# Graph network layer 2: five tiles summed by adding gathers, ten count blocks loaded one stage earlier

## The chip, the cores and the metric

One core of a Trainium2 chip runs the whole program: TensorE (PE), VectorE (DVE), ScalarE (ACT), GpSimd (POOL), and SyncE (SP), which here only issues transfers. The metric is the device time of one execution in microseconds (us). The program before was timed three times: 2546.88, 2551.85 and 2559.0 us, median 2551.85 us.

## The reference

Four graph layers over 3125 nodes and 53,125 edges (25,000 random edges in both directions, and one loop per node), each followed by x + layer(x) and a layer norm. Only the second layer is changed:

```
def _L1_gnn_ref(x, src, dst, W_conv, b_conv, W1, b1, W2, b2):
    h = x * rsqrt(out_deg)[:, None]
    h = h @ W_conv                                  # 256 -> 128
    m = segment_sum(h[src], dst, num_segments=N)    # sum over the incoming edges
    h = m * rsqrt(in_deg)[:, None] + b_conv
    h = relu(h)
    h = relu(h @ W1.T + b1)
    return h @ W2.T + b2
```

The other layers are a weighted sum with two products (first), mean, maximum, minimum and deviation over the edges (third, called PNA in the code), and a weighted sum with one product (fourth).

## The kernel before

**Nodes and tiles.** The 3125 nodes are padded to 3200, that is 25 tiles of 128. They are ranked by ascending in-degree, so that rank tile 0 holds the nodes of lowest degree. Five tiles make a group (`GT` = 5), five groups the graph (`NG` = 5). On the inputs that the reference draws, the largest degree in rank tiles 0 to 4 is 9, 11, 12, 13 and 13.

**The dense table.** The first stage builds a table `dense` in DRAM: for each pair (destination rank, source node) the summed edge weight and the number of edges, side by side. A segment sum becomes a product with this table. For one group of 640 destinations and one source tile, a block of it is 640 KB.

**First layer's products (lines 848 to 975).** Per group: hidden product, output product, layer norm, store of x1 to DRAM from SP, and the second layer's input h1 (`gcn_input`, in node order, kept on the chip). SP waits for x1 of a group, stores it, waits for the store.

**Second layer (lines 1024 to 1208).** SP loads the 125 blocks (5 groups of 25) into a ring of five buffers, `wt3`; a buffer is loaded again when PE has used its block. PE runs, per block, two products with 320 columns each (four PE instructions in the profile), which sum into two banks. Between the blocks of group g, at fixed block numbers, it runs the steps of group g-1: `first_product` before block 1, `second_product` before 3, `turn_x2` before 11 and 12, `pna_products(g, i)` before 13, 15, 17, 19 and 21. After block 24 it runs `scales`, whose result ACT copies (line 1145) before DVE can read the sum (line 1191) and set the banks free for the next group. After the last group these steps run with no blocks between them.

POOL first loads ten small weights, then gathers 25 tiles of x1 in rank order (line 1044) into `big_a`; DVE's loop starts when these have landed. Then POOL waits for the results of `pna_products` and scatters them to DRAM (line 1049).

Of the kernel before, what the change touches and what calls it, by code (L numbers as in the profile page):

```python
# [24 lines left out]
P = 128  # L25
N, E, D = 3125, 53125, 256
# [59 lines left out]
def build(nc, x, xT, src, dst, w, L0_W1, L0_b1, L0_W2, L0_b2, L1_Wc, L1_bc, L1_W1T, L1_b1, L1_W2T, L1_b2,  # L86
          L2_preW, L2_preb, L2_postW, L2_postb, L2_mixW, L2_mixb, L3_W, L3_b, out):
    def dram(name, shape, dt):
        return nc.dram_tensor(name, shape, dt, kind="Internal").ap()
# [7 lines left out]
    p2_dram = dram("p2_dram", (NP + 1, D), F32)  # L97
    x3_dram = dram("x3_dram", (NP + 1, D), F32)

    whole = ExitStack()  # L100
    with whole:
# [25 lines left out]
        plan = sb("plan", [1, 5 * NT + NG + 2 + LT + 2], I32)  # L127
# [4 lines left out]
        low_quads, low_rings = plan[:, 5 * NT + NG + 2:5 * NT + NG + 2 + LT], plan[:, 5 * NT + NG + 2 + LT:]  # L132

        slot_k = sb("slot_k", [P, K])
        tab_edge = sb("tab_edge", [P, NT, K, 2], I32)
# [61 lines left out]
        def gather(to, table, index):  # L197
            return nc.gpsimd.indirect_dma_start(to, None, table, IndirectOffsetOnAxis(ap=index, axis=0))  # L198
# [92 lines left out]
        with nc.Block() as block:  # L291
            @block.sync
            def _(sp):
                sp.dma_start(end_i[:, 0, :], dst).then_inc(ends_in, 16)
                sp.dma_start(end_i[:, 1, :], src).then_inc(w_read, 16)
                sp.dma_start(w_in[:, :], w).then_inc(w_read, 16)
                sp.wait_ge(zero_set, 2)

                sp.dma_start(p2_dram[NP:NP + 1, :], lowrow[:, :]).then_inc(pads_out, 16)
                sp.dma_start(x3_dram[NP:NP + 1, :], zeros[0:1, 0:D]).then_inc(pads_out, 16)  # L300
                sp.wait_ge(pair_ready, 2)
                sp.dma_start(edges.rearrange("(p c) two -> p (c two)", p=P),
                             pairs[:, :, :].rearrange("p c two -> p (c two)")).then_inc(edges_out, 16)
                sp.dma_start(dense[DUMMY:SPARE, :].rearrange("(p c) two -> p (c two)", p=P),
                             zeros[:, 0:2 * NT * K]).then_inc(pads_out, 16)
                for t in range(ZERO_A):
                    sp.dma_start(rows[t], zeros[:, :]).then_inc(zero_out[t // ZG], 16)
                sp.wait_ge(keyt_ready, 1)
                sp.dma_start(keys_dram.rearrange("o (t p) -> (o t) p", p=P), key_t[:, :]).then_inc(key_out, 16)
                sp.wait_ge(key_out, 16)  # L310
                sp.dma_start(key_row[:, :], keys_dram.to_broadcast([P, NP])).then_inc(key_in, 16)
                for t in range(ZERO_A, ZERO_B):
                    sp.dma_start(rows[t], zeros[:, :]).then_inc(zero_out[t // ZG], 16)
                sp.wait_ge(pads_out, 48)
# [177 lines left out]
        with nc.Block() as block:  # L492
# [152 lines left out]
            def _(dve):  # L645
# [12 lines left out]
                s(nc.vector.tensor_scalar(tmp_i, ki, 1, None, ALU.add))  # L658
                s(nc.vector.tensor_scalar(windows, ki, WINDOW - 1, None, ALU.add))
# [7 lines left out]
                s(nc.vector.tensor_scalar(tmp_i, tmp_i, 1, HALF, ALU.max, ALU.min))  # L667
                s(nc.vector.tensor_scalar(windows, windows, 1, None, ALU.max))
# [61 lines left out]
                for g in range(NG):  # L730
# [13 lines left out]
                    s(nc.vector.tensor_copy(first_src[:, at], work[:, at, 0]))  # L744
                    s(nc.vector.tensor_tensor(again[:, :, :], work[:, at, :], base, ALU.subtract))
# [82 lines left out]
        h1 = maker(late)("h1", [P, NT * HID1])  # L828
        ph = ExitStack()
# [9 lines left out]
        x1t = psb2("x1t", [P, 2, GT * P])  # L839
        w_in2, x_in2, hid_psum, hid_ready, out_psum, y_ready, step2, stored = (sem(n) for n in (  # L840
            "w_in2", "x_in2", "hid_psum", "hid_ready", "out_psum", "y_ready", "step2", "stored"))
        x1_ready, x1_out, t_psum, t_ready, h_psum, h1_ready = (sem(n) for n in (
            "x1_ready", "x1_out", "t_psum", "t_ready", "h_psum", "h1_ready"))
# [4 lines left out]
        with nc.Block() as block:  # L848
            @block.sync
            def _(sp):  # L850
# [6 lines left out]
                             ).then_inc(x_in2, 16)  # L857
                x1_rows = x1_dram.rearrange("(g t p) d -> g p t d", t=GT, p=P)
                sp.sem_inc(stored, 1)
                with sp.Fori(0, NG) as g:  # L860
                    hold(sp, x1_ready, g * GT + GT)
                    sp.dma_start(x1_rows[ds(g, 1), :, :, :].rearrange("o p t d -> p (o t) d"), x1g[:, :, :]
                                 ).then_inc(x1_out, 16)

                    hold(sp, x1_out, g * 16 + 16)
                    sp.sem_inc(stored, 1)
                sp.wait_ge(x_in2, 16)
                sp.wait_ge(x1_out, 16 * NG)

# [117 lines left out]
        wt3 = psb3("wt3", [P, WR, GTP, 2])  # L987
# [10 lines left out]
        x2t = psb3("x2t", [P, 2, GTP])  # L998
        block3_in = [sem(f"block3_in{i}") for i in range(WR)]
# [6 lines left out]
        var4, dev4 = sem("var4"), sem("dev4")  # L1006
        STEP4 = 7
        halves = banks[:, 0:2, 0:HGT]
# [15 lines left out]
        with nc.Block() as block:  # L1024
            @block.sync
            def _(sp):
                sp.sem_inc(block_used, WR)
                load_blocks(sp, wt3, block3_in, block_used, 0, NG)

            @block.gpsimd  # L1030
            def _(pool):
# [15 lines left out]
                for t in range(NT):  # L1047
                    pool.wait_ge(p_ready, t + 2)
                    scatter(p2_dram, node_of_rank[:, t, 0:1], big_a[:, t * D:(t + 1) * D]).then_inc(p_out, 16)
# [3 lines left out]
            def _(pe):  # L1053
# [28 lines left out]
                def turn_x2(g, k):  # L1082
                    pe.wait_ge(x2_ready, g * GT + GT)

                    pe.wait_ge(scale_ready, g + 1)
                    pe.wait_ge(x2t_ready, g * 2 + 1 + k)
                    for i in range(GT):
                        last = nc.tensor.transpose(five[:, i * P:(i + 1) * P],
                                                   big_c[:, g * GW + i * D + k * P:g * GW + i * D + (k + 1) * P], ident[:, :])
                    last.then_inc(x2t_psum, 1)  # L1090

                def pna_products(g, i):
# [10 lines left out]
                    for k in range(2):  # L1103
# [4 lines left out]

                between = {1: lambda g: first_product(g), 3: lambda g: second_product(g),
                           11: lambda g: turn_x2(g, 0), 12: lambda g: turn_x2(g, 1)}  # L1110
                for i in range(GT):
                    between[13 + 2 * i] = lambda g, i=i: pna_products(g, i)
                pe.wait_ge(ones_set, 1)
                for g in range(NG):

                    pe.wait_ge(sum_read, g + 1)
                    for b in range(NT):
                        if g > 0 and b in between:
                            between[b](g - 1)
                        pe.wait_ge(block3_in[b % WR], g * (16 * NT // WR) + 16 * (b // WR + 1))  # L1120
                        for h in range(2):
                            last = nc.tensor.matmul(banks[:, h, 0:HGT], h1[:, b * HID1:(b + 1) * HID1],  # L1122
                                                    wt3[:, b % WR, h * HGT:(h + 1) * HGT, 1],
                                                    start=b == 0, stop=b == NT - 1)
                        last.then_inc(block_used, 1)
                    scales(g)
                    pe.wait_ge(w_in4, 160)
                for b in sorted(between):
                    between[b](NG - 1)

            @block.scalar
            def _(act):
# [8 lines left out]
                with act.Fori(0, NG) as g:  # L1141
# [3 lines left out]
                    nc.scalar.activation(scale_row[:, ds(g * GTP, GTP)], five, ACT.Copy).then_inc(scale_ready, 1)  # L1145
# [10 lines left out]
                    for i in range(GT):  # L1156
                        hold(act, pq_psum, g * GT + (i + 1))

                        nc.scalar.activation(big_a[:, ds(g * GW + i * D, D)], banks[:, 4 + i % 2, 0:D], ACT.Copy  # L1159
# [3 lines left out]
            def _(dve):  # L1163
# [16 lines left out]
                with dve.Fori(0, NG) as g:  # L1180
# [4 lines left out]
                                            in_scale[:, ds(g * GT, GT), None].to_broadcast([P, GT, P]), ALU.mult  # L1185
                                            ).then_inc(diag_ready, 1)

                    hold(dve, block_used, g * NT + (NT + WR))
                    hold(dve, scale_ready, g + 1)

                    nc.vector.tensor_tensor(hmt[:, :].rearrange("p (h n) -> p h n", h=2), halves,
                                            scale_row[:, ds(g * GTP, GTP)].rearrange("p (h n) -> p h n", h=2), ALU.mult
                                            ).then_inc(sum_read, 1)
                    for i in range(GT):
                        hold(dve, out4_psum, g * GT + (i + 1))
                        nc.vector.tensor_tensor(y4[:, i, :], banks[:, 4 + i % 2, 0:D],
                                                big_a[:, ds(g * GW + i * D, D)], ALU.add).then_inc(y4_ready, 1)
                    hold(dve, y4_ready, g * GT + (GT + 2))
                    s(nc.vector.tensor_tensor(y4[:, :, :], y4[:, :, :], b2c[:, None, :].to_broadcast([P, GT, D]), ALU.add))
                    layer_norm(dve, s, lambda i: y4[:, i, :], lambda i: big_c[:, ds(g * GW + i * D, D)],  # L1200
                               lambda i, ins: ins.then_inc(x2_ready, 1), g, var4, dev4)
                    for i in range(GT):
                        hold(dve, pq_psum, g * GT + (i + 1))
                        at = ds(g * GW + i * D, D)
# [635 lines left out]
```

## Time and profile before

| | |
|---|---|
| median of three runs | 2551.85 us (2546.88 to 2559.0) |
| the profiled execution's own time | 2551.26 us |
| its span, first to last instruction | 2549.6 us |
| PE busy | 1777.6 us, 70% |
| DVE busy | 1521.3 us, 60% |
| POOL busy | 1358.9 us, 53% |
| ACT busy | 537.0 us, 21% |
| mean granted clock of PE | 0.934 |

All times within the profile are microseconds from the first instruction. A PE row of `x4` is four instructions run back to back; PEld is the loading of their weights, which overlaps. The bracket at a row's end says how long the engine had been idle and what ended it. The granted clock 1.00 stands for 2.4 GHz, 0.50 for 1.2 GHz.

### The profile page before, as it was taken

The numbers are of one execution on the slowest core, as the hardware profiler recorded it, in microseconds if no ns is written. First come the engines' busy times: TensorE is split into PE (matmuls) and PEld (weight loads), VectorE is DVE, ScalarE is ACT, GpSimd is POOL, SyncE is SP. The second block draws the span as 40 slices with busy tenths as digits, with TensorE's granted clock in tenths as the row PEclk, the third lists the DMA queues.
The fourth block names the chain that finished last, engine by engine and source line by source line (L and its number), as shares of the span: only waits on it lengthen the run. The fifth ranks groups of instructions, "written<-read, shape, count | busy, mean of one in ns | idle before, by whom it ended". The sixth has DMA issues, their size and how long they took to land. (4 is left out here: it accounts for less than half of the span.)

```text
span 2549.6 us, 40630 instructions
## 1 busy us (share of the span) xinstructions
PE 1777.6 (70%) x9108; PEld 1323.5 (52%) x9108; DVE 1521.3 (60%) x2617; ACT 537.0 (21%) x894; POOL 1358.9 (53%) x1508
## 2 busy tenths in 40 slices
PE   4000000699995537857998389999999999949985
PEld 4000000466664326634555277887888888725653
DVE  7767888777774332211222288888888778613462
ACT  0500000122221101210111143444444444400000
POOL 5363778776667740040110176456666656627675
PEclk9999999999997778869999689999999999969988
DMA  4978630477763312059998233223222223249984
GB/s 199 376 268 315 242 120 1 125 217 217 218 205 104 104 52 83 31 169 324 318 318 283 68 106 93 70 77 87 85 84 84 85 79 91 93 142 343 340 262 134
DMA packets 290222, 421.18 MB, mean 165 GB/s; under 512 B 34954, under 2 KB 257623, under 8 KB 283364
## 3 DMA queue, kind: packets, MB, share of 16 engines
q1 hardware_dynamic: 232820, 313.23, 37.1%
q0 software_dynamic: 53632, 103.38, 13.8%
q10 hardware_dynamic: 3696, 3.67, 0.4%
q8 instruction: 36, 0.59, 0.1%
q14 instruction: 38, 0.31, 0.0%
HBM read 323.24 MB, written 97.01 MB: 165 GB/s over the span
## 5 line engine op out<-in xcount | busy, mean ns | idle before, releaser
L198 POOL DMA_INDIRECT big_a<-p_dram,pna_stage x480 | 456.0, 950 | 281.7 <-DVE banks L1467 150.7
L201 POOL DMA_INDIRECT dense<-dense_stage x456 | 473.5, 1038 | 178.7 <-issue 152.3
L618 PE MATMUL banks<-turned_w,xg 128*128 128x320 f32 x1000 | 300.8, 445 | 141.0 <-DVEq L797 121.2
L606 PE MATMUL banks<-ident,wt 128*128 128x128 f32 x625 | 97.8, 295 | 303.4 <-DMA wt<-dense 302.5
L618 PEld LDWEIGHTS banks<-turned_w,xg 128*128 128x128 f32 x1000 | 183.9, 196 | 220.9 <-issue 167.4
L809 DVE TENSOR_TENSOR big_b<-big_b,banks 128x640 f32<-128x640 f32 x250 | 205.4, 821 | 102.3 <-PE banks L618 63.7
L606 PEld LDWEIGHTS banks<-ident,wt 128*128 128x128 f32 x625 | 93.6, 206 | 322.7 <-issue 308.5
L1509 ACT ACTIVATE m<-z 128x512 f32 x238 | 148.0, 630 | 330.0 <-PE banks L1566 269.6
L1650 PE MATMUL banks<-wt,big_b 128*128 128x320 f32 x600 | 183.3, 456 | 39.5 <-DMA wt<-dense 37.8
L1545 PE MATMUL banks<-wpost,aggt 128*128 128x512 f32 x400 | 205.3, 595 | 0.0
L639 ACT ACTIVATE turned_w<-banks 128x640 f32<-128x640 f32 x125 | 86.1, 704 | 537.9 <-PE banks L606 536.3
L1122 PE MATMUL banks<-wt,h 128*128 128x320 f32 x500 | 168.3, 475 | 41.6 <-DMA wt<-dense 32.5
L198 POOL DMA_INDIRECT big_a<-x_dram,low_stage x161 | 154.6, 960 | 66.7 <-issue 43.5
L1462 DVE TENSOR_TENSOR z<-big_a,banks 128x512 f32 x238 | 161.3, 678 | 44.7 <-ACT m L1509 35.4
L1566 PE MATMUL banks<-ident,m 128*128 128x128 f32 x1428 | 182.2, 278 | 1.6 <-ACT m L1509 1.5
L1566 PE MATMUL banks<-ident,sq 128*128 128x128 f32 x1428 | 179.5, 276 | 0.0
L1566 PEld LDWEIGHTS banks<-ident,m 128*128 128x128 f32 x1428 | 171.8, 194 | 2.2 <-issue 2.2
L1566 PEld LDWEIGHTS banks<-ident,sq 128*128 128x128 f32 x1428 | 169.7, 193 | 0.0
L1650 PEld LDWEIGHTS banks<-wt,big_b 128*128 128x128 f32 x600 | 111.3, 191 | 111.1 <-issue 34.7
L1465 DVE TENSOR_TENSOR banks<-big_a,banks 128x512 f32<-128x512 f32 x238 | 163.6, 687 | 0.0
L1467 DVE TENSOR_TENSOR banks<-big_a,banks 128x512 f32<-128x512 f32 x238 | 163.5, 687 | 0.0
L201 POOL DMA_INDIRECT p_dram<-big_a,node_of_rank x25 | 24.0, 962 | 261.6 <-ACT big_a L1159 261.6
(285 smaller groups left out, 2799.3 us busy)
## 6 DMA issues: line engine op xcount, KB each, us to landing
wt<-dense SPq DMA_DIRECT2D x325, 640.0 KB, 9.9
dense<-zeros SPq DMA_DIRECT2D x50, 1600.0 KB, 5.9
big_a<-p_dram,pna_stage POOLq DMA_INDIRECT x480
dense<-dense_stage POOLq DMA_INDIRECT x456
big_b<-in_xT SPq DMA_DIRECT2D x1, 3200.0 KB, 13.7
big_c<-in_x SPq DMA_DIRECT2D x1, 3200.0 KB, 15.4
x_dram<-x1g SPq DMA_DIRECT2D x5, 640.0 KB, 3.2
big_b<-x_dram ACTq DMA_DIRECT2D x5, 640.0 KB, 4.5
```

The source lines that it names most:

```text
L198: return nc.gpsimd.indirect_dma_start(to, None, table, IndirectOffsetOnAxis(ap=index, axis=0))
L201: return nc.gpsimd.indirect_dma_start(table, IndirectOffsetOnAxis(ap=index, axis=0), rows, None, **how)
L606: last = nc.tensor.transpose(flat[:, (q % 2) * 1024 + i * P:(q % 2) * 1024 + (i + 1) * P], wt[:, q, i, :, 0], ident[:, :])
L618: last = nc.tensor.matmul(banks[:, 4 + 2 * h + half, 0:HGT], xg[:, h * P:(h + 1) * P], turned_w[:, q, half * HGT:(half + 1) * HGT], start= ...
L809: nc.vector.tensor_tensor(at, at, banks[:, 4 + 2 * h:6 + 2 * h, 0:HGT], ALU.add).then_inc(agg_done, 1)
L1122: last = nc.tensor.matmul(banks[:, h, 0:HGT], h1[:, b * HID1:(b + 1) * HID1], wt3[:, b % WR, h * HGT:(h + 1) * HGT, 1], start=b == 0, stop ...
L1462: nc.vector.tensor_tensor(z[:, ds(at, 1), :].rearrange("p o (u d) -> p (o u) d", u=2), row, q_at[:, None, :].to_broadcast([P, 2, D]), ALU. ...
L1465: nc.vector.tensor_tensor(mx, row, mx, ALU.max).then_inc(run_done, 1)
L1467: nc.vector.tensor_tensor(mn, row, mn, ALU.min).then_inc(run_done, 1)
L1545: nc.tensor.matmul(banks[:, 6, :], aggt[:, t % 2, c, :], wpost[:, c, 0:2 * D], start=c == 0, stop=c == 7)
L1566: last = nc.tensor.matmul(bank[:, (2 * part + c % 2) * P:(2 * part + c % 2 + 1) * P], data[:, h, c * P:(c + 1) * P], mat if h == 0 and c < ...
L1650: last = nc.tensor.matmul(banks[:, 2 * k + h, 0:HGT], big_b[:, b * D + k * P:b * D + (k + 1) * P], wt6[:, b % WR, h * HGT:(h + 1) * HGT, 0 ...
```

## The change

The second layer's sums over groups 1 to 4 stay products with `dense`. Group 0, the five tiles of lowest degree, is summed otherwise: h1 is also stored to DRAM (`h1_dram`, in node order), and POOL gathers, for each of the five tiles, the row of each node's first edge, and then adds the rows of the further edges with gathers that accumulate into the same tile. There are 2 * few + 1 such rounds of five gathers, with few = (largest degree of tile 4) >> 1; nodes with fewer edges read a row of zeros. Each gather waits for the landing of the one before into the same tile. 25 of the 125 blocks are no longer loaded or multiplied.

The groups' steps run in the order 1, 2, 0, 3, 4 (`turn_of`). The steps of group 1 lie among the blocks of group 2 as before, those of group 2 and then of group 0 both among the blocks of group 3, closer together, and those of group 3 among the blocks of group 4.

The first ten blocks of group 1 are loaded during the first layer's products, five into `wt3` (which is now allocated a stage earlier) and five into `big_d`, which is not in use yet. The loops of ACT, DVE and SP are written out. POOL's scatters stand behind its adding gathers.

```
 # first layer's stage, SP
+for b in range(AHEAD):                       # AHEAD = 10
+    to = wt3[:, b, :, :] if b < WR else ahead[:, b - WR, :, :]
+    sp.dma_start(to..., dense_by_group[1, b]).then_inc(ahead_in, 16)
 sp.sem_inc(stored, 1)
 with sp.Fori(0, NG) as g:
     ...
     hold(sp, x1_out, g * 16 + 16)
     sp.sem_inc(stored, 1)
+    hold(sp, h1_ready, g * GT + (GT + 1))
+    sp.dma_start(h1_rows[ds(g, 1), ...], h1[...]).then_inc(h1_out, 16)
+sp.wait_ge(ahead_in, 16 * AHEAD)
 sp.wait_ge(x1_out, 16 * NG)
+sp.wait_ge(h1_out, 16 * NG)

 # second layer, SP
-load_blocks(sp, wt3, block3_in, block_used, 0, NG)
+for b in range(AHEAD, (NG - 1) * NT):
+    sp.wait_ge(block_used, b - AHEAD + 1 if b < AHEAD + WR else b - WR + 1)
+    sp.dma_start(wt3[:, b % WR, :, :]..., dense_by_group[1 + b // NT, b % NT]).then_inc(block3_in[b % WR], 16)

 # second layer, POOL, behind the 25 gathers of x1
+few = pool.value_load(few_slots, min_val=1, max_val=(K - 1) // 2)
+stage_slot(0, 0)                             # copies the indices of one round
+pool.wait_ge(few_staged, 1)
+for i in range(GT):
+    gather(few_sum[:, i, :], h1_dram, few_stage[:, 0, i:i + 1]).then_inc(few_land[i], 16)
+stage_slot(1, 1)
+with pool.Fori(0, few) as it:
+    for half in range(2):
+        hold(pool, few_staged, it * 2 + (half + 2))
+        for i in range(GT):
+            hold(pool, few_land[i], it * 32 + (16 * half + 16))
+            gather(few_sum[:, i, :], h1_dram, few_stage[:, 1 - half, i:i + 1], compute_op=ALU.add
+                   ).then_inc(few_land[i], 16)
+        stage_slot(bounded(pool, it * 2 + (half + 2), 2, K - 1), half)
+...
+pool.sem_inc(few_ready, 1)

 # second layer, PE
+def turn_few(g):
+    scales(g)
+    pe.wait_ge(scale_ready, g + 1)
+    pe.wait_ge(few_ready, 1)
+    for i in range(GT):
+        last = nc.tensor.transpose(five[:, i * P:(i + 1) * P], few_sum[:, i, :], ident[:, :])
+    last.then_inc(few_psum, 1)
+spread, tight = (1, 3, 11, 12, 13, 15, 17, 19, 21), (1, 2, 6, 7, 8, 9, 10, 11, 12)
+between = [[], steps_of(0, spread), steps_of(1, tight) + [(13, turn_few, 2)]
+           + steps_of(2, (14, 15, 19, 20, 21, 22, 22, 23, 24)), steps_of(3, spread)]
```

In the planning stage DVE gets three small instructions more: two for `few_slots` and one copy of the source indices of group 0 (`few_src`, 128 x 200). SP stores one more row of zeros.

## Rows read from the trace of the kernel before

**Rows 1.** Windows: stretch, length, busy time and instructions by engine, PE clock, DMA share, GB/s

```profile
966.00:1115.00 149.00, 122.03 (x510) 97.81 (x508) 38.62 (x111) 31.45 (x61) 0.20 (x1) 0.86 0.11 38
1115.00:1185.00 70.00, 43.98 (x110) 21.92 (x110) 2.17 (x7) 3.25 (x5) 29.79 (x35) 0.78 1.05 332
1185.00:1440.00 255.00, 223.58 (x760) 139.91 (x760) 63.94 (x169) 29.08 (x54) 24.04 (x25) 0.94 0.82 262
```

**Rows 2.** Timeline around the second layer's first group: start, length, engine, line

```profile
1111.88 1.40 ACT L945 ACTIVATE h<-banks,out_scale 128x128 f32<-128x128 f32 x5 [4.30 <-PE banks L910]
...
1115.25 43.53 SPq L1018 DMA_DIRECT2D wt<-dense  x17
...
1118.45 0.17 DVE L1173 TENSOR_SCALAR amp<-amp 128x25 f32<-128x25 f32 x1
...
1119.85 2.47 PE L1122 MATMUL banks<-wt,h 128*128 128x320 f32 x4 [8.00 <-DMA wt<-dense]
...
1150.33 1.39 PE L1122 MATMUL banks<-wt,h 128*128 128x320 f32 x4 [0.72 <-DMA wt<-dense]
...
1152.97 1.39 PE L1122 MATMUL banks<-wt,h 128*128 128x320 f32 x4 [1.25 <-DMA wt<-dense]
...
1180.83 1.40 PE L1122 MATMUL banks<-wt,h 128*128 128x320 f32 x4 [0.49 <-DMA wt<-dense]
...
1185.51 1.72 PE L1122 MATMUL banks<-wt,h 128*128 128x320 f32 x4 [2.17 <-issue]
```

**Rows 3.** Timeline of the third group, and the starts of the next two

```profile
1240.18 1.77 PE L1122 MATMUL banks<-wt,h 128*128 128x320 f32 x4 [2.15 <-issue]
...
1249.06 0.70 PE L1079 MATMUL banks<-w2t,h2t 128*128 128x256 f32 x2 [0.27 <-DVE y L1196]
...
1249.38 5.45 PEld L1122 LDWEIGHTS banks<-wt,h 128*128 128x128 f32 x20
...
1255.27 1.70 DVE L189 TENSOR_SCALAR big_c<-y,mv,rstd 128x256 f32 x5 [0.20 <-DVE rstd L186]
...
1255.65 1.40 PE L1122 MATMUL banks<-wt,h 128*128 128x320 f32 x4 [0.29 <-DMA wt<-dense]
...
1257.54 1.39 PE L1122 MATMUL banks<-wt,h 128*128 128x320 f32 x4 [0.49 <-DMA wt<-dense]
...
1268.96 0.90 PEld L1101 LDWEIGHTS banks<-wp,x2t 128*128 128x128 f32 x4
...
1273.80 0.90 PEld L1101 LDWEIGHTS banks<-wp,x2t 128*128 128x128 f32 x4
...
1294.25 1.37 PE L1122 MATMUL banks<-wt,h 128*128 128x320 f32 x4 [2.16 <-issue]
...
1348.26 1.36 PE L1122 MATMUL banks<-wt,h 128*128 128x320 f32 x4 [2.16 <-issue]
...
1399.57 0.82 DVE L1191 TENSOR_TENSOR hmt<-banks,scale_row 128x640 f32<-128x640 f32 x1 [5.05 <-ACT scale_row L1145]
```

**Rows 4.** Windows at two starts of PE work, columns as in rows 1

```profile
1240.00:1245.00 5.00, 4.82 (x12) 3.09 (x13) 0.08 (x1) 1.62 (x2) 0.00 (x0) 0.66 1.01 331
...
965.00:971.00 6.00, 5.71 (x11) 3.77 (x12) 0.00 (x0) 0.79 (x1) 0.00 (x0) 0.50 1.09 357
971.00:978.00 7.00, 6.12 (x22) 3.91 (x21) 0.00 (x0) 2.38 (x3) 0.00 (x0) 0.98 0.30 95
```

**Rows 5.** SP's own waits in the first layer's stage: total, times, longest

```profile
SPq L866 <- DMA x_dram<-x1g: 13.3, 5, 2.7
```

**Rows 6.** DMA rate in 40 slices of the stretch from 973 to 997

```profile
GB/s 104 51 0 0 0 0 0 0 0 0 0 0 0 0 0 0 0 0 0 0 0 0 0 0 0 0 14 0 0 27 0 0 0 0 0 0 0 0 0 0
```

**Rows 7.** POOL's gathers by line: count, ns min/median/max, first and last start, landing

```profile
L198 POOL DMA_INDIRECT big_a<-x_dram,node_of_rank x25: 942/946/1037, 1121.4 to 1151.5; - x25
...
L198 POOL DMA_INDIRECT big_a<-x_dram,low_stage x161: 942/946/1889, 2268.4 to 2504.0; - x161
...
DMA to landing us min/median/max: 2.7/5.9/8.7
```

More of the change, by code:

```diff
@@ L97, in build @@
     p2_dram = dram("p2_dram", (NP + 1, D), F32)
+    h1_dram = dram("h1_dram", (NP + 1, HID1), F32)
     x3_dram = dram("x3_dram", (NP + 1, D), F32)
@@ L195, in deviation, with gather @@
             nc.scalar.activation(dev[:, :], mv[:, :, 1], ACT.Sqrt, bias=eps[:, :]).then_inc(std_ready, 1)
-        def gather(to, table, index):
-            return nc.gpsimd.indirect_dma_start(to, None, table, IndirectOffsetOnAxis(ap=index, axis=0))
+        def gather(to, table, index, **how):
+            return nc.gpsimd.indirect_dma_start(to, None, table, IndirectOffsetOnAxis(ap=index, axis=0), **how)
         def scatter(table, index, rows, **how):
@@ L744, in _ @@
                     s(nc.vector.tensor_copy(first_src[:, at], work[:, at, 0]))
+                    if g == 0:
+                        s(nc.vector.tensor_copy(few_src[:, :, :], work[:, at, :]))
                     s(nc.vector.tensor_tensor(again[:, :, :], work[:, at, :], base, ALU.subtract))
@@ L828, in build @@
         h1 = maker(late)("h1", [P, NT * HID1])
+        wt3 = maker(late)("wt3", [P, WR, GTP, 2])
+        ahead = big_d[:, :].rearrange("p (j n two) -> p j n two", j=WR, two=2)
+        AHEAD = 2 * WR
+        dense_by_group = dense[0:NP * NP, :].rearrange("(g i s p n) two -> g s p i (n two)", g=NG, i=GT, s=NT, p=P)
         ph = ExitStack()
@@ L1006, in build @@
         var4, dev4 = sem("var4"), sem("dev4")
+        few_land = [sem(f"few_land{i}") for i in range(GT)]
+        few_staged, few_ready, few_psum = sem("few_staged"), sem("few_ready"), sem("few_psum")
         STEP4 = 7
+        turn_of = [1, 2, 0, 3, 4]
+        place_of = {g: s for s, g in enumerate(turn_of)}
         halves = banks[:, 0:2, 0:HGT]
@@ L1106, in pna_products @@
                     last.then_inc(pq_psum, 1)
[L1109 to L1112, printed above, removed]
+                def turn_few(g):
+                    scales(g)
+                    pe.wait_ge(scale_ready, g + 1)
+                    pe.wait_ge(few_ready, 1)
+                    for i in range(GT):
+                        last = nc.tensor.transpose(five[:, i * P:(i + 1) * P], few_sum[:, i, :], ident[:, :])
+                    last.then_inc(few_psum, 1)
@@ new lines, in steps_of @@
+                def steps_of(g, at):
+                    what = [first_product, second_product, lambda g: turn_x2(g, 0), lambda g: turn_x2(g, 1)]
+                    what += [lambda g, i=i: pna_products(g, i) for i in range(GT)]
+                    return [(b, one, g) for b, one in zip(at, what)]
+                spread, tight = (1, 3, 11, 12, 13, 15, 17, 19, 21), (1, 2, 6, 7, 8, 9, 10, 11, 12)
+                between = [[], steps_of(0, spread), steps_of(1, tight) + [(13, turn_few, 2)]
+                           + steps_of(2, (14, 15, 19, 20, 21, 22, 22, 23, 24)), steps_of(3, spread)]
@@ L1113, in _ @@
                 pe.wait_ge(ones_set, 1)
-                for g in range(NG):
-                    pe.wait_ge(sum_read, g + 1)
+                for n, g in enumerate((1, 2, 3, 4)):
+                    pe.wait_ge(sum_read, 1 if g == 1 else place_of[g - 1] + 2)
                     for b in range(NT):
-                        if g > 0 and b in between:
-                            between[b](g - 1)
-                        pe.wait_ge(block3_in[b % WR], g * (16 * NT // WR) + 16 * (b // WR + 1))
+                        for at, one, s in between[n]:
+                            if at == b:
+                                one(s)
+                        seen_blocks = n * NT + b
+                        rows_of = ahead[:, b - WR, :, :] if WR <= seen_blocks < AHEAD else wt3[:, b % WR, :, :]
+                        if seen_blocks >= AHEAD:
+                            pe.wait_ge(block3_in[b % WR], 16 * ((seen_blocks - AHEAD) // WR + 1))
@@ L1127, in _ @@
                     pe.wait_ge(w_in4, 160)
-                for b in sorted(between):
-                    between[b](NG - 1)
+                for _, one, s in steps_of(4, spread):
+                    one(s)
             @block.scalar
@@ L1139, in _ @@
                 act.sem_inc(x2t_ready, 1)
-                with act.Fori(0, NG) as g:
+                for g in range(NG):
+                    at = turn_of[g]
                     hold(act, scale_psum, g + 1)
                     hold(act, sum_read, g + 1)
-                    nc.scalar.activation(scale_row[:, ds(g * GTP, GTP)], five, ACT.Copy).then_inc(scale_ready, 1)
+                    nc.scalar.activation(scale_row[:, at * GTP:(at + 1) * GTP], five, ACT.Copy).then_inc(scale_ready, 1)
                     hold(act, sum_read, g + 2)
@@ L1179, in _ @@
                 dve.wait_ge(x1rank_in, 16 * NT)
-                with dve.Fori(0, NG) as g:
+                for g in range(NG):
+                    mine = turn_of[g]
                     s = Steps(dve, step4, g * STEP4, (const_step, CONSTS))
```

71 lines of the change are left out of this document (48 added, 23 removed).

## The prediction

> **What bounds the kernel now.** I read the table of windows first, to see which stage the change touches. The stages run one after the other, so a microsecond saved in one is a microsecond saved at the end. The second layer starts at 1115 and ends at about 1440; up to 1185, its first group, DMA carries 332 GB/s and PE is busy 44 of 70 us, and behind that PE is busy 224 of 255 us [rows 1]. So the first group is bound by transfers and the later ones mostly by PE.
>
> The timeline says how. In the first group PE waits for a block each time: blocks come every 2.64 us while POOL's gathers run beside them (1150.33 to 1152.97), and the last one starts at 1180.83; the next group starts at 1185.51 [rows 2]. Blocks with nothing beside them come every 1.89 us (1255.65 to 1257.54) [rows 3], which is 655 KB at 347 GB/s.
>
> A later group takes 54 us: the starts are 1185.51, 1240.18, 1294.25 and 1348.26, and DVE ends the last sum at 1400.39, 52.1 us on [rows 2, 3]. I take it apart. Twenty block instructions load weights in 5.45 us, so a block is 1.09 us of PE; I use 1.07, from the pace of their products [rows 3]. One `pna_products` and two blocks repeat every 4.84 us (1268.96 to 1273.80), so `pna_products` is 2.7 [rows 3]. Then 25 blocks are 26.8, five `pna_products` 13.5, first and second product 1.1 and 3.3, two `turn_x2` 1.5, `scales` 1.4, and the wait for ACT and DVE at the end 2.2 [rows 3]: 49.8 us. The other four are some 1.6 us of waits for blocks (two of them shown, 0.29 and 0.49) and 2.7 us of lower clock: in the five us from 1240 the granted clock averages 0.66, between 1.2 and 2.4 GHz, behind the wait at the group's start [rows 3, 4].
>
> **The change part by part.** The sum is made on the profiled execution, 2551.26 us, of which its span is 2549.6; it lies 0.6 us below the median.
>
> Planning stage: three small DVE instructions. The nearest row is DVE's small one of 0.17 us (line 1173) [rows 2]; three of them 0.5 us if none is hidden, none if all are. I take **+0.5**.
>
> Ten blocks loaded early: behind x's load DMA is all but idle from 973.6 to 997, when the first store of x1 falls due [rows 6]. Ten blocks take 10 * 1.89 = 18.9 us, to about 992. They are hidden; without that gap they would push SP's first store by up to 18.9 us. Four of the five stores of h1 are hidden too: SP otherwise only waits for the next x1. The last is not. ACT ends h1 at 1113.28 [rows 2] and the stage ended there; now SP has to issue 320 KB and wait. A store of twice that size makes SP wait 13.3 / 5 = 2.7 us [rows 5], with 0.4 for the issue **+3.1**. Bounds: 1.5 if half the bytes take half the time, 4 if it starts late.
>
> First group: PE may begin when DVE has released the sum, after line 1173 at 1118.62, while its first block came 1.2 us later [rows 2]. With the 3.1 it begins at 1121.8, on ten blocks that lie there. At the start of the first layer PE ran at 0.50 for six us of unbroken work and then at 0.98 [rows 4]; by that the ten blocks are done by 1136. Block 10 is requested after block 0, at about 1124. From there fifteen blocks (9.8 MB) and the 25 gathers of x1 (3.3 MB) share the DMA engines: 13.1 MB at 347 GB/s are 37.8 us, so the last block lands at about 1164 and PE ends at 1165.2. `scales`, ACT and DVE add 3.5: the next group starts at 1168.7, where it was 1185.5. **Sum -16.8**, the 3.1 included. Bounds: -20 if the small transfers cost less than their bytes, -12 if they cost more. The weights are loaded before, while no block is on its way.
>
> Blocks with the steps of group 1: as before, 54.7, 54.1, 54.0 or 52.1 us [rows 2, 3], but the adding gathers lie beside them. A gather of h1 is 64 KB each 1.25 us, 52 GB/s, which leaves 295 to the blocks: 2.2 us each. Blocks 3 to 12 go at the pace of the DMA, five of them with the ring drained: 5 * 0.33 = 1.6. I take 55.5 us, to 1224.2.
>
> Blocks with the steps of groups 2 and 0: 25 blocks 26.8, ten `pna_products` 27, products 2 * 4.4, four `turn_x2` 3, `turn_few`'s transposes 0.75, two `scales` 2.8, and the end 2.2 give 71.4. To this come waits, since the steps lie closer. From the end of `second_product` (1249.76) to the layer norm's end (1256.97) 7.2 us pass [rows 3]; four blocks lie between now, 4.3, so PE waits 3, twice. `scales` needs DVE's next diagonal, about 1 us late, twice; the copy of its result holds up `turn_few` 1.2 us, and `first_product` waits 1 us for DVE and ACT. That is 10.2, and two starts at the lower clock some 3: **85 us**, to 1309. Bounds 80 and 90. DMA needs 25 * 1.89 = 47 us of these and is not the bound.
>
> Blocks with the steps of group 3: 53 us, to 1362.2, where it was 1400.4. So the three stretches are 193.5 for 215 us: **-21.5**. The steps of group 4 at the end are what they were.
>
> What must hold for that: `few_ready`. The largest degree of tile 4, 13, gives few = 6, thirteen rounds of five gathers, 65 in all. A gather takes POOL 0.95 us and 0.30 lie between two, the 25 of x1 start from 1121.4 to 1151.5 [rows 7]. Five are 6.25 us, with the copy of the indices 6.5. But each gather also waits for the one a round before it. No row shows an accumulating gather. The nearest, gathers of twice the bytes beside block loads, land 2.7, 5.9 and 8.7 us after issue (least, median, most) [rows 7]. With the median the round is bound by issue, with the longest by landing at 9. I take 6.9, nearer the median. The first round starts at 1156.5 and the last gather has landed 12 * 6.9 + 6.3 + 5.9 = 95 us later, at 1251.5. PE asks for it at about 1265 (thirteen blocks, all steps of group 2, `scales` and its copy, 41 us from 1224.2). So there are 13 us of room, up to rounds of 8.0 us. Behind it on POOL stand the scatters of group 1's and 2's results, for which nothing waits before the end of the stage: they catch up at 1.25 us each.
>
> Sum: +0.5 - 16.8 - 21.5 = -37.8, so 2551.3 - 37.8 = 2513.5 for the profiled execution, and **2514 us** beside the median.
>
> **The rivals.** (1) The adding gathers come somewhat late: a round takes 8 to 11 us, because landing bounds it, as the 8.7 us row allows, or because POOL takes longer to issue one that adds. At 9.5 us the last lands at 1156.5 + 12 * 9.5 + 12.2 = 1282.7, PE waits 18 us at `turn_few`, and the time is 2532. Against it speaks the median of 5.9. (2) The other side: an adding gather reads and writes its destination row by row and lands later than 12 us, or holds the DMA engines. The gain of 37.8 is used up when PE waits 38 us, `few_ready` at 1303, rounds of 11.2 us; at 13 us a round the last lands at 1156.5 + 12 * 13 + 16 = 1328.5, PE waits 63.5 and the time is 2577. No row speaks for it, but none shows such a gather. (3) The gathers are in time, but the crowded group of blocks is dearer: each wait also drops the clock, as behind the wait at 1240 [rows 4]. Five waits with 2.7 us each instead of two, and 5 us more of waits for blocks, give 13 us: 2527.
>
> **How the numbers follow.** The forecast has 0.60, the first rival 0.16, the second 0.08, the third 0.16. The predicted time is that of the forecast, 2514. Its own range is 2505 (both low bounds and little lost to the clock) to 2523. The range for 8 in 10 takes in the third and most of the first: **2504 to 2541**. Runs of this kernel differ by 0.5%, 13 us, which is what a measurement can tell from no change: faster means under 2539. That is the forecast and the third rival, and four fifths of the first: 0.87. Within 0.5% 0.06, rounds of 10 to 12 us; slower 0.07, the second.
>
> **What the profile would show.** PE's first block product at about 1121 to 1122, ten without a wait for DMA; the second group of blocks starting near 1169; line 1122's instructions 400, not 500; starts near 1224 and 1309; POOL's 65 gathers ending near 1250, and `turn_few`'s transposes not idle for long before them. The prediction is wrong if these transposes wait for POOL or DMA by tens of us, if a block beside adding gathers takes over 3 us, or if the stretch with two groups' steps takes over 90 us without such a wait.

## The result and the profile after

The median went from 2558.05 us (14 runs, 2546.88 to 2571.93) to 2537.85 us (14 runs, 2526.43 to 2545.73), the two kernels' runs taken side by side. The ratio is 0.9917, 95% interval 0.9895 to 0.9939: 20 us or 0.8% faster, where 37.8 us were forecast. (The kernel before ran 6 us above the median of its first three runs here, so the gain tells more than the time itself.) The profiled execution of the changed kernel took 2545.70 us with a span of 2544.0 us. Its direct comparison with the profiled execution of the kernel before misleads: the first layer's stage began at 972.70 us in it and at 956.76 in the kernel before, and in the ten other executions below between 952.0 and 971.8. So I compare the stretches from there on.

Section 1 of the page of the changed kernel, busy time by engine:

```profile
PE 1748.1 (69%) x9013; PEld 1305.6 (51%) x9013; DVE 1522.2 (60%) x2620; ACT 537.4 (21%) x894; POOL 1477.2 (58%) x1587
```

Its timeline, at the places that answer to [rows 2, 3]: start, duration, engine and line, and in brackets the idle time before with what ended it.

```profile
1125.70 1.40 ACT L967 ACTIVATE h<-banks,out_scale 128x128 f32<-128x128 f32 x5 [4.29 <-PE banks L932]
1127.35 0.38 SPq L885 DMA_DIRECT2D h_dram<-h  x1
...
1135.35 7.44 PE L1195 MATMUL banks<-wt,h 128*128 128x320 f32 x20 [9.68 <-DVEq L1248]
1137.85 50.68 SPq L1056 DMA_DIRECT2D wt<-dense  x21
1142.63 5.81 PE L1195 MATMUL banks<-big_d,h 128*128 128x320 f32 x20
1152.06 1.40 PE L1195 MATMUL banks<-wt,h 128*128 128x320 f32 x4 [1.19 <-DMA wt<-dense]
1154.70 1.39 PE L1195 MATMUL banks<-wt,h 128*128 128x320 f32 x4 [1.25 <-DMA wt<-dense]
...
1182.56 1.39 PE L1195 MATMUL banks<-wt,h 128*128 128x320 f32 x4 [0.70 <-DMA wt<-dense]
1185.84 0.82 DVE L1268 TENSOR_TENSOR hmt<-banks,scale_row 128x640 f32<-128x640 f32 x1 [10.61 <-ACT scale_row L1219]
...
1242.21 0.82 DVE L1268 TENSOR_TENSOR hmt<-banks,scale_row 128x640 f32<-128x640 f32 x1 [5.78 <-ACT scale_row L1219]
...
1256.54 0.76 PE L1144 MATMUL banks<-ident,big_c 128*128 128x128 f32 x5 [2.46 <-DVE big_c L192]
...
1299.76 1.30 PE L1170 MATMUL banks<-ident,few_sum 128*128 128x128 f32 x5 [19.23 <-POOLq L1097]
...
1315.09 0.77 PE L1144 MATMUL banks<-ident,big_c 128*128 128x128 f32 x5 [2.33 <-DVE big_c L192]
...
1340.39 0.82 DVE L1268 TENSOR_TENSOR hmt<-banks,scale_row 128x640 f32<-128x640 f32 x1 [2.27 <-ACT scale_row L1219]
1391.62 0.82 DVE L1268 TENSOR_TENSOR hmt<-banks,scale_row 128x640 f32<-128x640 f32 x1 [4.83 <-ACT scale_row L1219]
...
1435.72 0.51 POOL L1393 MEMSET nothing<- 1x512 bf16 x1 [7.62 <-POOLq L119]
```

The first ten blocks (40 products, from `wt` and `big_d`) run from 1135.35 with no wait for a transfer; behind them PE again waits for blocks, which come every 2.64 us at first (1152.06 to 1154.70). The groups of blocks end with DVE's line 1268, at 1185.84, 1242.21, 1340.39 and 1391.62. Between the second and third of these stands what the forecast did not have: PE is idle 19.23 us before `turn_few`'s transposes (line 1170) until POOL's sequencer gives `few_ready` (line 1097).

The table of windows says the same by engine; its columns are the window, its length, each engine's busy time and instructions, PE's granted clock, DMA's share and GB/s.

```profile
1125.70:1185.80 60.10, 40.15 (x110) 22.33 (x110) 1.95 (x7) 5.12 (x10) 42.83 (x49) 0.80 0.91 281
1185.80:1242.20 56.40, 49.46 (x174) 30.46 (x174) 13.07 (x34) 5.96 (x12) 43.96 (x35) 1.00 1.15 330
1242.20:1340.40 98.20, 71.01 (x253) 45.11 (x253) 26.24 (x69) 11.91 (x22) 59.53 (x49) 0.88 0.78 216
1340.40:1391.60 51.20, 48.38 (x174) 30.78 (x174) 13.04 (x34) 5.96 (x11) 4.84 (x5) 1.00 0.87 279
```

PE is busy 49.5 of 56.4 us in the second window and 48.4 of 51.2 in the fourth; in the third it is idle 27 of 98. The same ends of groups in the kernel before, where the line is 1191, and POOL's first row of the next stage; the fifth end, 1399.57, stands in [rows 3], and the next stage's row of the change is the last of its timeline above.

```profile
1184.58 0.82 DVE L1191 TENSOR_TENSOR hmt<-banks,scale_row 128x640 f32<-128x640 f32 x1 [25.90 <-ACT scale_row L1145]
1239.26 0.82 DVE L1191 TENSOR_TENSOR hmt<-banks,scale_row 128x640 f32<-128x640 f32 x1 [4.77 <-ACT scale_row L1145]
1293.32 0.82 DVE L1191 TENSOR_TENSOR hmt<-banks,scale_row 128x640 f32<-128x640 f32 x1 [5.05 <-ACT scale_row L1145]
1347.34 0.82 DVE L1191 TENSOR_TENSOR hmt<-banks,scale_row 128x640 f32<-128x640 f32 x1 [5.05 <-ACT scale_row L1145]
...
1445.59 0.51 POOL L1314 MEMSET nothing<- 1x512 bf16 x1 [7.47 <-POOLq L118]
```

From the start of ACT's last h1 in the first layer (1111.88 before, 1125.70 after) the steps compare so, in us; what lies between it and POOL's row of the next stage I call the second layer:

| stretch | before | forecast | after |
|---|---|---|---|
| ACT's last h1 to the end of the first group of blocks | 72.7 | 55.9 | 60.1 |
| second group of blocks | 54.7 | 55.5 | 56.4 |
| next group, with the steps of two groups | 54.1 and 54.0 (two groups) | 85 | 98.2, 19.2 of it the wait |
| last group of blocks | 52.2 | 53 | 51.2 |
| from there to the next stage's first POOL row | 46.0 | 46.0 | 44.1 |
| sum | 333.7 | 295.4 | 310.0 |

The second layer is 23.7 us shorter, not 38.3 (the forecast's 16.8 + 21.5); the difference is 14.6, and the wait alone is 19.2. The medians give 20.2 and not 23.7. From POOL's row to the end of the span the two profiles of the changed kernel take 1108.3 and 1108.0 us, those of the kernel before 1104.0 both times, and the other runs 1102.4 to 1107.8; whether that part is longer by the change or by scatter no run tells. Why `few_ready` is late stands on POOL. Its timeline beside the second group of blocks:

```profile
1195.73 0.77 POOL L1079 COPY few_stage<-few_src 128x5 int32 x1
1197.49 1.55 POOL L201 DMA_INDIRECT few_sum<-h_dram,few_stage  x1 [1.00 <-POOL few_stage L1079]
1199.35 1.54 POOL L201 DMA_INDIRECT few_sum<-h_dram,few_stage  x1 [0.31 <-issue]
...
1204.89 1.54 POOL L201 DMA_INDIRECT few_sum<-h_dram,few_stage  x1 [0.30 <-issue]
1205.87 0.77 POOL L1079 COPY few_stage<-few_src 128x5 int32 x1
1207.57 1.55 POOL L201 DMA_INDIRECT few_sum<-h_dram,few_stage  x1 [0.93 <-POOL few_stage L1079]
```

And the view of the gathers' tile: durations in ns (least, median, most) with the first and last start, then the time from issue to landing and what POOL waited for (us, times):

```profile
L201 POOL DMA_INDIRECT few_sum<-h_dram,few_stage x65: 942/1542/2166, 1169.8 to 1296.4; - x65
DMA to landing us min/median/max: 3.2/6.5/7.9
  DMA few_sum<-h_dram,few_stage: 2.2, 3
```

An adding gather occupies POOL 1.54 us; a plain one took 0.94 to 0.95 [rows 7]. A round is 10.08 us here (1197.49 to 1207.57), not 6.9, and it is bound by issue: 0.30 us stand between two gathers, and only 2.2 us in three waits are for a landing.

The 1.54 us are not POOL held up by busy DMA engines either. While PE waits and no block is on its way (window and columns as above), the engines carry 35 GB/s, and a gather still takes 1.54 us. The view of the DMA in the same window says that these gathers landed 3.9 us after issue in the median.

```profile
1284.00:1299.00 15.00, 0.00 (x0) 0.00 (x0) 0.00 (x0) 0.00 (x0) 11.37 (x10) 0.50 0.30 35
```

```profile
1290.84 1.54 POOL L201 DMA_INDIRECT few_sum<-h_dram,few_stage  x1 [0.30 <-issue]
1292.69 1.54 POOL L201 DMA_INDIRECT few_sum<-h_dram,few_stage  x1 [0.30 <-issue]
```

### The profile page after: what moved, and what is told of

Read it like the earlier page. It is cut to its first block and busy times, and to the rows that moved or that the text cites. A ratio compares the mean times of both kernels' runs of the same rounds, so it can differ in the third digit from the quotient of the medians.

```text
span 2544.0 us, 39739 instructions
## 1 busy us (share of the span) xinstructions
PE 1748.1 (69%) x9013; PEld 1305.6 (51%) x9013; DVE 1522.2 (60%) x2620; ACT 537.4 (21%) x894; POOL 1477.2 (58%) x1587
## 5 line engine op out<-in xcount | busy, mean ns | idle before, releaser
L201 POOL DMA_INDIRECT big_a<-p_dram,pna_stage x480 | 462.6, 964 | 275.5 <-DVE banks L1546 140.3
L622 PE MATMUL banks<-turned_w,xg 128*128 128x320 f32 x1000 | 306.2, 451 | 149.7 <-DVEq L805 130.8
L1541 DVE TENSOR_TENSOR z<-big_a,banks 128x512 f32 x238 | 161.5, 679 | 44.7 <-ACT m L1588 34.9
L810 DVE TENSOR_REDUCE deg_part<-wt 128x640 f32 x125 | 101.6, 813 | 93.7 <-DMA wt<-dense 93.3
L1593 ACT ACTIVATE sq<-m 128x512 f32<-128x512 f32 x238 | 146.5, 626 | 42.4 <-PE banks L1645 24.0
```

The source lines that it names most:

```text
L622: last = nc.tensor.matmul(banks[:, 4 + 2 * h + half, 0:HGT], xg[:, h * P:(h + 1) * P], turned_w[:, q, half * HGT:(half + 1) * HGT], start= ...
L1541: nc.vector.tensor_tensor(z[:, ds(at, 1), :].rearrange("p o (u d) -> p (o u) d", u=2), row, q_at[:, None, :].to_broadcast([P, 2, D]), ALU. ...
```

## The experiments

Three theories stood after the result. A: POOL's own time to issue an adding gather makes the round, and without it the forecast holds. B: the landing, or the DMA engines, make it. C: the rounds are too many or the crowded stretch is dear whatever POOL does. The trace above already speaks against B; the letters in the recorded expectations are those of each experiment.

**e1_plain.** The same loop, rounds and traffic of reads, but the gathers overwrite, so group 0's sums are left out.

```
-gather(few_sum[:, i, :], h1_dram, few_stage[:, 1 - half, i:i + 1], compute_op=ALU.add
+gather(few_sum[:, i, :], h1_dram, few_stage[:, 1 - half, i:i + 1]
```

> The changed kernel, but the sixty later gathers overwrite few_sum instead of adding (group 0's sums are left out, so that only the last edge's row is kept). Theory A (POOL's own time for a gather that adds, 1.54 us where a plain one takes 0.95, sets the round of 10.15 us, and that the 19 us wait of TensorE at turn_few): gathers of 0.95 us, rounds of 6.5 to 7 us, few_ready some 38 us earlier, the wait at turn_few gone, the second layer 19 us shorter than in the changed kernel. Theory B (the loop with its waits on landings and its register values sets the round, adding or not): gathers stay near 1.5 us, rounds near 10, the wait stays near 19 us.

Measured: 2517.89 us (4 runs), ratio to the kernel before 0.9877, 95% interval 0.984 to 0.9915 (in brackets from here on). The second layer took 294.5 us, 39.3 less than before; 38.3 was forecast. The view of the tile, and a round and `turn_few` in its timeline:

```profile
L201 POOL DMA_INDIRECT few_sum<-h_dram,few_stage x65: 941/947/1887, 1148.5 to 1245.9; - x65
DMA to landing us min/median/max: 5.3/5.9/9.2
```

```profile
1155.98 0.97 POOL L201 DMA_INDIRECT few_sum<-h_dram,few_stage  x1 [0.97 <-DMA few_sum<-h_dram,few_stage]
...
1161.96 0.20 POOL L1079 COPY few_stage<-few_src 128x5 int32 x1
1163.11 0.97 POOL L201 DMA_INDIRECT few_sum<-h_dram,few_stage  x1 [0.95 <-DMA few_sum<-h_dram,few_stage]
...
1259.56 0.77 PE L1170 MATMUL banks<-ident,few_sum 128*128 128x128 f32 x5 [0.79 <-ACT scale_row L1219]
```

The wait is gone: PE waits 0.79 us, and for ACT. What remains in the round, 7.1 us here and 7.7 on average ((1245.9 - 1153.5) / 12), is now partly bound by the landing of the round before (POOL waits 18.1 us for it in 29 waits): the 6.9 of the forecast was a little short too, and still inside its room of 8.0. A is borne out, and the B of the expectation, the loop itself, is out. This run alone does not tell issue from landing, since both belong to the adding; that is told by the 2.2 us and the window above.

**e2_later.** The adding gathers stay; the sum of group 0 is used one group of blocks later.

```
-turn_of = [1, 2, 0, 3, 4]
+turn_of = [1, 2, 3, 0, 4]
-between = [[], steps_of(0, spread), steps_of(1, tight) + [(13, turn_few, 2)]
-           + steps_of(2, (14, ..., 24)), steps_of(3, spread)]
+between = [[], steps_of(0, spread), steps_of(1, spread), steps_of(2, tight)
+           + [(13, turn_few, 3)] + steps_of(3, (14, ..., 24))]
```

> The changed kernel, with the steps of groups 3 and 0 exchanged: group 2's among the blocks of group 3 at the old spacing, group 3's and then group 0's among the blocks of group 4. TensorE asks for few_ready some 45 to 55 us later. Theory A (the wait of 19 us at turn_few is all that is lost there, and the rest of the crowded stretch costs the same wherever it stands): the wait is gone, the second layer is 17 to 20 us shorter than in the changed kernel, the crowded stretch 79 us, the others 52 to 56. Theory C (the wait only hid work that was late anyway, such as block loads held up by the gathers): under 8 us come back, and the stretches between lengthen.

Measured: 2519.32 us (6 runs), ratio 0.9866 [0.9834, 0.9898] to the kernel before, where the change has 0.9917. The second layer took 296.5 us.

```profile
L201 POOL DMA_INDIRECT few_sum<-h_dram,few_stage x65: 944/1540/2649, 1157.8 to 1285.2; - x65
```

```profile
1326.14 0.77 PE L1170 MATMUL banks<-ident,few_sum 128*128 128x128 f32 x5 [0.79 <-ACT scale_row L1219]
```

The gathers are as slow as in the change, but PE asks for their sum 40 us after the last was issued. The groups of blocks took 55.4, 56.5 and 80.8 us: the crowded stretch costs about 80 without the wait, wherever it stands. That speaks against C. With e7_later_no_copies below, from which it can't be told, this is the best version run that computes everything, and its number of rounds still follows the input.

**e4_early_only.** The kernel before with the ten early blocks alone, all 125 blocks and the old order kept.

```
+for b in range(AHEAD):                       # in the first layer's stage, before x1's stores
+    sp.dma_start(to..., dense_by_group[0, b]).then_inc(ahead_in, 16)
...
-load_blocks(sp, wt3, block3_in, block_used, 0, NG)
+for b in range(AHEAD, NG * NT): ...
```

> The kernel before, with its first ten blocks (of group 0) loaded during the first layer's products as in the change, and all 125 blocks multiplied; no gathers of h1, no store of h1. Theory of the prediction (the last of the fifteen blocks and the 25 gathers of x1 bind, on the bytes): from the end of the first layer's last ACT work to the second group's first block 72.2 us in the kernel before becomes 53 to 56, the total is 16 to 19 us shorter than before. Rival (the start of the second layer is bound otherwise, the fixed time before TensorE may start or the lower clock): 60 us or more, under 12 us gained. The first layer's own stretch stays within 1 us of the kernel before (153 to 155 us).

Measured: 2533.38 us (9 runs), ratio 0.9933 [0.9909, 0.9956]; from ACT's last h1 to the end of the first group 56.6 us for 72.7, the second layer 14.5 us shorter. The change's 60.1 are 3.6 us more. PE's first product starts 6.65 us behind ACT's last h1 (1110.07) here and 9.65 in the change, so the store of h1 costs 3.0 of these (3.1 was forecast); the rest lies in the burst of loads below.

```profile
1116.72 7.23 PE L1137 MATMUL banks<-wt,h 128*128 128x320 f32 x20 [6.69 <-DVEq L1189]
```

The 56.6 itself is 3.8 above the forecast less its store, 52.8. The place is the burst of loads: from SP's first one to the last block's product are 43.7 us here (1119.22 to 1162.87) and 44.7 in the change (1137.85 to 1182.56), where I had 40. The DMA view of the change from the first issue to the last product, 1137.85 to 1182.56, in forty slices of 1.12 us:

```profile
GB/s 154 114 51 154 353 372 356 352 338 349 349 346 349 361 361 349 338 334 346 348 348 347 354 367 340 350 331 348 349 347 348 349 367 331 325 334 338 347 337 349
DMA packets 12046, 14.51 MB, mean 325 GB/s; under 512 B 800, under 2 KB 11072, under 8 KB 12046
...
q1 hardware_dynamic: 10525, 10.52, 74.1%
q0 software_dynamic: 1521, 3.99, 30.6%
```

The full rate comes in the fifth slice, some 4.5 us after the first issue, where I had it from the first request on. That makes 2.9 of the 44.7 us, since 14.51 MB at 347 GB/s are 41.8. The other 4.0 us, 41.8 for 37.8, are bytes that I left out: 14.5 MB moved where I had 13.1. The queue of the blocks (q1) carried 10.5 MB, 0.7 more than the fifteen blocks, since the next group's are already on their way. POOL's queue (q0) carried 4.0, 0.7 more than the gathers of x1: the first eight gathers of h1 and the last of the small weights (`bp`, issued at 1137.34, landed 6.4 us later), which I had before the blocks. Against these 6.9 us stand the 2.2 that my 40 had above the 37.8 of the transfer. In e4_early_only the same window moves 14.2 MB at a mean of 326 GB/s.

**e6_no_copies.** Gathers add, but read their indices straight from `few_src`, in an unrolled loop; no copies between rounds.

```
-with pool.Fori(0, few) as it: ...            # two rounds, each with stage_slot
+for k in range(1, 13):
+    for i in range(GT):
+        pool.wait_ge(few_land[i], 16 * k)
+        gather(few_sum[:, i, :], h1_dram, few_src[:, i, k:k + 1], compute_op=ALU.add).then_inc(few_land[i], 16)
```

> The changed kernel, with the twelve adding rounds written out and their indices read straight from few_src, so that the copy of each round's five indices and its semaphore are gone (twelve rounds whatever the input, right for this one). Theory A (POOL's own instruction time binds): the round is 5 * 1.84 = 9.2 us where it was 10.15, few_ready about 11 us earlier, the wait at turn_few 8 us, the total 11 us shorter than the changed kernel. Theory B (landing binds): rounds stay at 10, nothing gained.

Measured: 2523.0 us (4 runs), ratio 0.9881 [0.9842, 0.9921].

```profile
L201 POOL DMA_INDIRECT few_sum<-h_dram,few_src x60: 1531/1540/2856, 1175.0 to 1286.4; - x60
```

```profile
1290.11 1.30 PE L1165 MATMUL banks<-ident,few_sum 128*128 128x128 f32 x5 [8.28 <-POOLq L1093]
```

With neither the loop nor the copies a gather still takes 1.54 us, so it is the adding and not the loop's registers. The round falls to 5 * 1.84 = 9.2 us, 9.4 with the few longer gathers ((1286.4 - 1175.0) / 59 * 5), and the wait from 19.2 to 8.3 us. It is right for these inputs only, since the twelve rounds are written out.

**e5_few_only.** The change without the ten early blocks.

```
-AHEAD = 2 * WR
+AHEAD = 0
-    sp.wait_ge(block_used, b - AHEAD + 1 if b < AHEAD + WR else b - WR + 1)
+    if b >= WR: sp.wait_ge(block_used, b - WR + 1)
-sp.wait_ge(ahead_in, 16 * AHEAD)
```

> The changed kernel without the ten early blocks: all 25 blocks of group 1 are loaded in the second layer. Theory A (the parts add, the gathers wait for nothing of the early blocks): from the first layer's last ACT work to the first sum 72.7 + 3.6 us for the store of h1, some 76, where the changed kernel has 60.1; the adding gathers start and end where they did, so TensorE, 16 us later, now waits some 4 us or not at all for few_ready where it waited 19. So the total is 4 us or less above the changed kernel, and 20 us below the kernel before. Rival (the wait is not set by a fixed end of the chain): the wait stays near 19 us and the total is 16 us above the changed kernel.

Measured: 2536.57 us (4 runs), ratio 0.993 [0.991, 0.995], not to be told from the change.

```profile
1292.32 1.30 PE L1170 MATMUL banks<-ident,few_sum 128*128 128x128 f32 x5 [3.17 <-POOLq L1097]
```

The first group took 79.4 us, 19.3 more than in the change, and the wait fell by 16.1 us. The chain of gathers begins behind the store of h1 and the gathers of x1, not behind blocks: 44.1 us behind ACT's last h1 in both kernels; with it as the bound, the early blocks brought PE earlier to the same wait. The second layer is 313.5 us here, 310.0 in the change.

**before_again and after_again.** The two kernels unchanged, one more profiled execution of each.

> The kernel before, once more, for its profile. Theory (the time up to the first layer's stage differs from execution to execution by more than the planning's three small instructions): the first layer's stage starts anywhere from 945 to 975 us; from there to the end of the second layer 489 us, within 2.

> The changed kernel, once more, for its profile. Theory: the first layer's stage again starts anywhere from 945 to 975 us, not always at 972 as in the first profile; from there to the end of the second layer 463 us, within 2; the wait at turn_few 19 us, within 2.

Measured: 2553.92 and 2532.4 us. The stretches of the kernel before repeat within 0.7 us (73.3, 54.1, 54.0, 54.0, 52.3, then 46.0). The change repeats too, with a wait of 22.3 us and a second layer of 312.6 us:

```profile
1285.86 1.30 PE L1170 MATMUL banks<-ident,few_sum 128*128 128x128 f32 x5 [22.26 <-POOLq L1097]
```

**e9_half_rows.** Adding gathers of 64 columns, 256 B a row, in place of 512 B; whole sums for group 0 are left out.

```
-gather(few_sum[:, i, :], h1_dram, ..., compute_op=ALU.add
+gather(few_sum[:, i, 0:HID1 // 2], h1_dram.rearrange("n (two d) -> (n two) d", two=2), ..., compute_op=ALU.add
```

> The changed kernel with adding gathers of 64 columns instead of 128 (256 bytes a row, from a view with rows of half the length, so that group 0's sums are other rows' halves). Theory A1 (POOL's time for a gather that adds goes by its 128 rows, not by its bytes): 1.54 us each as before, the wait at turn_few stays 19 us. Rival A2 (it goes by the bytes read and written): 1.25 us or less each, rounds of 8.7 us or less and a wait under 5 us.

Measured (one execution): 2541.36 us, and PE waits 24.6 us.

```profile
L201 POOL DMA_INDIRECT few_sum<-h_dram,few_stage x65: 947/1541/2770, 1163.4 to 1291.8; - x65
```

Half the bytes, the same 1.54 us: POOL's price does not go by the bytes. The second group of blocks took 52.7 us for 56.4, with less traffic beside it, so that PE came earlier to the wait. The wait is 5.4 us above the change's and 2.3 above that of its second execution, 22.3.

**e3_no_adds.** Only the first round of gathers; the rest of group 0's sums is left out.

```
-for k in range(1, 13):                       # of e6_no_copies
+for k in range(1, 1):
```

> The changed kernel with the first round of five plain gathers alone; the sixty adding gathers are left out (group 0's sums are the first edge's row). It tells what these gathers cost the block loads beside the wait at turn_few. Theory A (they cost 19 us by the wait and little beside it): the wait gone; from the first layer's last ACT work to the first sum 59 us (60.1 in the changed kernel), the next stretch 54 (56.4 and 55.6), the crowded one 79, the second layer 290 to 293 us where the changed kernel has 310, that is 2 to 4 us below the kernel with plain gathers. Rival (their traffic is dear, since an adding gather also reads its destination): the first two stretches shorten by over 6 us together.

Measured: 2511.22 us (4 runs), ratio 0.9827 [0.979, 0.9864], second layer 289.3 us. The second group of blocks took 51.5 us, so the adding gathers' traffic costs 4 to 5 us there (55.6 and 56.4 in the change's two profiles; with the plain gathers of e1_plain the group took 56.6, no less); the crowded stretch stays at 80.7. This is about all that can be had from group 0's path: 5 us in the second layer below e1_plain.

**e7_later_no_copies.** e2_later and e6_no_copies together.

> Both edits at once: groups 3 and 0 exchanged, and the adding rounds written out without the copies of the indices. Theory A (only the time at which few_ready comes counted, and with the exchange it comes early enough): nothing is added to the exchange alone, the second layer 296 us within 2, the total within 4 us of that run. Rival (POOL's work matters beyond few_ready, through the scatters that queue behind it): several us less than with the exchange alone.

Measured: 2521.6 us (4 runs), ratio 0.9859 [0.982, 0.9897], second layer 298.95 us. It adds nothing to e2_later (0.9866): once the sum is used later, 1 us less in a round is worth nothing.

## Why the prediction was wrong in size

By its own steps:

- **Planning stage, +0.5.** Not to be told: the first layer's stage starts anywhere between 952 and 973 us in the changed kernels' executions and at 957, 958 and 962 in three with the old planning code.
- **Ten blocks loaded early, hidden: right.** From the first layer's first load to ACT's last h1 are 152.1 to 155.4 us in all kernels, 155.1 in the kernel before. All ten are multiplied without a wait.
- **Store of h1, +3.1: right**, 3.0 measured by PE's first product (9.65 - 6.65).
- **First group, -16.8: mis-sized by 4.2**, 12.6 measured. PE began where it should (9.7 us behind ACT's last h1, forecast 9.9). The term "13.1 MB at 347 GB/s are 37.8 us" was short twice: 14.5 MB moved (+4.0), and the rate came late (+2.9); 2.2 us of room in the forecast took up a part.
- **Second group, 55.5: right**, 56.4 and 55.6.
- **Crowded stretch, 85: a little high**, 79.0 less the wait. I had priced the two layer norms' waits at 3 us, and they are 2.5 and 2.3 (1256.54 and 1315.09); `scales` waited 0.54 and 0.57 for DVE's diagonal where I had 1 each; and of the two starts that I had at the lower clock one ran at 1.00 (1242 to 1247) and the other, behind the wait, at 0.70 (1299 to 1305). With PE asking for the few sums 154.8 us behind ACT's last h1 (1299.76 - 19.23 - 1125.70) where 153.1 was forecast, this part of the plan was right.
- **Last group, 53: right**, 51.2.
- **The step that failed** is "I take 6.9, nearer the median" for a round of adding gathers, and with it "there are 13 us of room". The doubt was put on the landing, and priced from landings; the issue was taken from [rows 7] as if adding were free for POOL. It is 1.54 for 0.95 us, and the copy beside it 0.77 for 0.20. The first rival, given 0.16, is what happened, through the second of its two causes: rounds of 10.1 us instead of 9.5, a wait of 19.2 us instead of 18. Its gain, 37.8 - 18 = 19.8 us, is close to the 20.2 that the medians give. That is in part luck: the first group gave 4.2 us less, the crowded stretch 6 us more, and 3.5 us lie between the second layer's gain and the medians'.

With the wait removed by either way, plain gathers (-39.3 us in the second layer) or a later use (-37.2), the second layer gains what was forecast (-38.3). That this comes within about 1 us is luck again, the first group's loss against the crowded stretch's gain; that the wait was what was missing is not. The third rival (a dearer crowded stretch) and the second (a kernel slower than before) are out: no run shows the stretch above 81 us without the wait. One sum of the recorded text does not come out: 0.60 + 0.16 + four fifths of 0.16 are 0.89, not 0.87.

The rule of the Trainium skill that stood in the prediction, "DMA: Bandwidth & Descriptors", section "SDMA does more than copy" (the adder stands in line with the stream), is not contradicted: adding gathers land in 6.5 us in the median and plain ones in 5.9 (e1_plain). It was no help either, since the price was on the issuing engine, of which it says nothing.

Open: why POOL takes 0.6 us more to issue a gather that adds, and why a copy beside it is slow. Only issue and landing were told apart, not the parts of the issue. Not tried: plain gathers into separate tiles with the sum on DVE.

## What to carry to other kernels

Price an operation that no row shows on each resource that it passes, the issuing engine too, and not only on the one that the doubt falls on. A chain of dependent operations in the background is safe by its room: the cheapest cure here was to use its result one group later, not to make it faster. And two gains are not a sum when the second only brings an engine earlier to the same wait: alone the early blocks gave 0.7% and the gathers 0.7%, together 0.8%.

## What the runs showed of the hardware

- An indirect gather of 128 rows occupies POOL 0.95 us (at 512 B and at 1 KB a row), one that adds 1.54 us (at 512 B and at 256 B), with 0.30 us between two. The 1.54 us stay while the DMA engines carry only 35 GB/s.
- A 128x5 copy on POOL took 0.20 us among plain gathers and 0.77 us among adding ones.
- A burst of 640 KB loads behind a quiet queue reached its full rate of some 350 GB/s about 4.5 us after the first was issued (after; 4.4 in e4_early_only).
- Adding gathers of 64 KB, one every 1.85 us, cost a group of blocks whose loads ran beside them 4 to 5 of its 56 us.
